# First graph's degrees in two column halves behind the transposes, roots in pairs; scores and two low halves between the residuals

## The chip, the cores and the metric

The kernel runs on the 8 cores of one Trainium2 chip. Every core computes two of 16 graphs on its own, with no traffic between cores. The metric is device time in microseconds (us) of the slowest core, so a core that is early gains nothing. In the text PE is the matrix engine, DVE the vector engine, ACT the scalar engine, POOL the general engine (GpSimd) and SP the engine that issues most transfers.

## The reference

Each graph has 512 nodes with 256 features and a dense adjacency of 512 x 512. Two layers follow one another, each with a residual and a layer norm:

```python
x = _layernorm(x + _L0_gnn_ref(x, adj, L0_gnn_kernel, L0_gnn_bias), axis=-1)
x = _layernorm(x + _L1_gnn_ref(x, adj, L1_gnn_Wv, L1_gnn_bv, L1_gnn_aw, L1_gnn_ab, L1_gnn_Wk, L1_gnn_bk), axis=-1)
```

The first layer is a graph convolution: `Ah = A + I`, `dh = rsqrt(row sums of Ah)`, `out = relu((dh Ah dh) X kernel + bias)`. The second is an attention over the graph: scores `sj`, `si` from `X @ Wv`, `e = leaky_relu(sj + si + ab)`, a transition matrix `A * exp(e)` normalised by rows, and `H = sum over k of T^k X Wk[k] + bk[k]` for k = 0, 1, 2, then relu.

## The kernel before

Nodes are cut into 4 blocks of 128 (index i for rows, j for the block summed over), features into 2 halves (f). Graphs are g = 0 and 1. Every engine runs one instruction list written out by hand in program order; an instruction waits for its semaphores, and everything behind it on that engine waits too.

The stages that the change touches, in order:

- `x @ kernel` on PE (`xk_hi_hi`, `xk_hi_lo`, `xk_lo_hi`), the product split in a high and a low half for accuracy.
- **Degrees** of graph 0: DVE sums two adjacency blocks at a time (`sum_pair`, L632, 512 columns), as the two halves of the adjacency land; PE multiplies the sums by a matrix of ones (`degrees`, L270, two matmuls of 512 columns into bank 4), which leaves every column sum in all rows; DVE picks the diagonal of each block (`pick_degrees`, L627, one masked reduce per block); POOL raises to the power -0.5 (`root_degrees`, L912, first block 0, then blocks 1 to 3 at once); ACT scales (`scale_xk`, L449, `xkd`), and PE aggregates (`aggregate`, L304). Between `degrees` and `aggregate` PE turns two blocks of x (`unturn_x`, L279) and makes the score weights (`score_weights`, L289).
- After the aggregation of graph 1, DVE makes per block the residual (`make_h0` L643, `make_r0` L653), its statistics (`row_stats` L659, `moments` L663) and variance plus epsilon (`add_eps` L667). POOL takes the root (`root` L923) and a shift (`make_shift` L930), ACT normalises (`norm_x1` L512) and PE transposes the result (`turn_x1` L316).
- Meanwhile PE makes V2 of graph 0 (`x1_w2`); two more columns of that product are the scores. DVE copies them out (`take_score` L677), ACT rounds V2 (`high_v2` L458, which waits for that block's score), DVE takes the remainder (`low_v2` L681).
- ACT then empties `x1_w10` of graph 0 (`take_u` L462), turns to graph 1 (`high_x1t` L454), and makes the leaky scores and exponentials of graph 0 (L474, L484).

Three waits on PE matter below: `turn_x1(1, 0)` needs two low halves of V2 (`v2_lo_done[0]` at 2), `turn_x1(1, 2)` needs the third low half and the third normalised block, and `x1_w10(1, 0)` writes a bank that the last `take_u(0, 3)` must have emptied (`u_taken[0]` at 4). On ACT, `norm_x1(1, 2)` stands ahead of `take_u(0, 0)` and all that follows.

Of the kernel before, what the change touches and what calls it, by code (L numbers as in the profile page):

```python
# [24 lines left out]
ALU = mybir.AluOpType  # L25
# [12 lines left out]
def graph_layers(nc, x, x_t, adj_t, kern, bias, w2, w1, w0, wv_t, small, bk, out):  # L38
    G, _, NB, F = x.shape
# [4 lines left out]


    XK_BANKS = (0, 1, 6, 7)
    DEG_BANK = 4
    SCORE_W_BANK = 5
    WARM_UP_BANK = 2
    AGG_BANKS = ((2, 3, 5, 2), (4, 5, 3, 0))  # L50
# [6 lines left out]
    with ExitStack() as ctx:  # L57
# [127 lines left out]
        def agg_ps(g, i):  # L185
            return bank[AGG_BANKS[g][i]][:, 0:F]

        def x_ps(i):
            return bank[AGG_BANKS[0][i]][:, F:2 * F]

# [41 lines left out]
        def _(pe):  # L232
# [28 lines left out]
                for i in range(NB):  # L261
                    pe.matmul(xk_ps(g, i), xt_hi[g][:, f, rows(i)], kern_lo[:, f, :], start=False, stop=False)

            def degrees(g, h, n):

                if g == 1:
                    pe.wait_ge(deg1_done[0], NB)
                pe.wait_ge(const_done, 5)
                pe.wait_ge(blocks_summed[g], h + 1 if g == 0 else 3)
                last = pe.matmul(bank[DEG_BANK][:, :], ones[:, :], block_sum[g][h], start=(h == 0),  # L270
                                 stop=(h == n - 1))
                if h == n - 1:
                    last.then_inc(deg_done[g], 1)

            def unturn_x(i):

                pe.wait_ge(const_done, 5)
                for f in range(FB):
                    pe.transpose(x_ps(i)[:, rows(f)], xt[0][:, f, rows(i)], ident[:, :])  # L279
# [12 lines left out]

            def aggregate(g, i, first=0, end=NB):

                if g == 0 and i >= 2 and first == 0:
                    pe.wait_ge(*((score_w_taken, 2) if i == 2 else (r0_done[0], 1)))
                if g == 1:
                    pe.wait_ge(*((deg1_done[1], NB), (h0_done[0], 3), (r0_done[0], 2), (xkd_done[1], 1))[i])
                pe.wait_ge(loop_added[g], i + 1)
                for j in range(first, end):  # L300
                    if i == 0:
                        pe.wait_ge(xkd_done[g], j + 1)
                    left = diag[g][:, i, :] if j == i else at[g][:, j, rows(i)]
                    last = pe.matmul(agg_ps(g, i), left, xkd[g][:, j, :], start=(j == 0), stop=(j == NB - 1))  # L304
                if end == NB:
                    last.then_inc(agg_done[g], 1)
# [87 lines left out]
            for g, f in ((0, 1), (1, 0), (1, 1)):  # L394
                xk_hi_hi(g, f)
                xk_hi_lo(g, f)
                xk_lo_hi(g, f)
            degrees(0, 0, 2)
            degrees(0, 1, 2)
            unturn_x(0)  # L400
            unturn_x(1)
            score_weights()
            aggregate(0, 0)
            aggregate(0, 1)
            aggregate(0, 2, 0, 2)
            degrees(1, 0, 1)
            aggregate(0, 2, 2, NB)
            aggregate(0, 3)
            aggregate(1, 0)
# [34 lines left out]
        def _(act):  # L444
# [7 lines left out]
            def high_x1t(g, h):  # L452
                act.wait_ge(turn_done[g], h + 1)
                act.activation(x1t_hi[g][:, :, columns(h)], turned(g, h), ACT.Copy).then_inc(x1t_hi_done[g], 1)  # L454
# [55 lines left out]
            def norm_x1(g, i):  # L510
                act.wait_ge(shift_done[0][g], i + 1)
                act.activation(x1[g][:, i, :], r0[g][:, i, :], ACT.Identity, scale=rstd[0][g][:, i:i + 1],  # L512
                               bias=shift[0][g][:, i:i + 1]).then_inc(x1_done[g], 1)
# [36 lines left out]
            norm_x1(0, 3)  # L550
            high_x1t(0, 0)
            high_x1t(0, 1)
            norm_x1(1, 0)
            norm_x1(1, 1)
            for i in range(NB):
                high_v2(0, i)
            norm_x1(1, 2)
            norm_x1(1, 3)
# [42 lines left out]
        def _(dve):  # L601
# [19 lines left out]

            def pick_degrees(g):

                dve.wait_ge(deg_done[g], 1)
                dve.wait_ge(const_done, 5)
                for i in range(NB):
                    dve.tensor_tensor_reduce(deg_terms[:, i, :], bank[DEG_BANK][:, rows(i)], ident[:, :], 1.0, 1.0,  # L627
                                             ALU.mult, ALU.add, deg1[g][:, i:i + 1]).then_inc(deg1_done[g], 1)

            def sum_pair(g, h):  # L630
                dve.wait_ge(ld_at[g][h], 16)
                dve.tensor_tensor(block_sum[g][h], at[g][:, 2 * h, :], at[g][:, 2 * h + 1, :], ALU.add)\  # L632
                   .then_inc(blocks_summed[g], 1)

            def sum_pairs(g):
                dve.wait_ge(blocks_summed[g], 2)
# [128 lines left out]
            low_xt(1, 0)  # L765
            low_xt(1, 1)
            sum_pair(0, 0)
            sum_pair(0, 1)
            pick_degrees(0)
            take_score_weights()  # L770
            sum_pair(1, 0)
# [30 lines left out]
            add_eps(0, 1, 0, 2)  # L802
            make_h0(1, 2)
            low_x1t(0, 1)
            make_r0(1, 2)
            row_stats(0, 1, 2)
            make_h0(1, 3)
            make_r0(1, 3)
            moments(0, 1, 2)
            row_stats(0, 1, 3)  # L810
            moments(0, 1, 3)
            add_eps(0, 1, 2, 2)
            take_score(0, 0)
            take_score(0, 1)
            take_score(0, 2)
            take_score(0, 3)
            sum_score_bias()
            source_scores(0)
            for i in range(NB):
                low_v2(0, i)  # L820
            low_x1t(1, 0)
            make_s(0, 0)
            low_x1t(1, 1)
# [84 lines left out]
        def _(pool):  # L908
# [64 lines left out]
            set_constants()  # L973
            for j in range(NB):
                add_loop(0, j)
            root_degrees(0, 0, 1)
            root_degrees(0, 1, 3)
            for j in range(NB):
                add_loop(1, j)
            root_degrees(1, 0, 2)  # L980
# [81 lines left out]
```

## Time and profile before

| | before |
| --- | --- |
| time, median of 3 runs (lowest to highest) | 83.27 us (82.75 to 83.87) |
| the profiled execution's own time | 83.38 us |
| its span on the slowest core (core 2); all cores | 81.6 us; 80.2 to 81.6 us |
| PE busy | 72.9 us (89%) |
| DVE, ACT, POOL busy | 57.4, 40.6, 35.0 us |
| chain that ended last: PE, DMA, DVE | 66%, 14%, 8% |

The profiled execution lies 0.11 us above the median. Its time is 1.78 us longer than its slowest core's span. Busy shares are means over the whole span; the chain of waits and the timeline say which engine holds up a given stage.

### The profile page before, as it was taken

Reading aid. Unit: us, or ns where it says so; the run is one execution under the profiler, and the core shown is the slowest. Engines: PE = TensorE matmul, PEld = TensorE weight load, DVE = VectorE, ACT = ScalarE, POOL = GpSimd, SP = SyncE. Lnnn points to the kernel's source line nnn. Section 1 sums busy time; section 2 is a strip of 40 time slices with the busy share of each in tenths; the row PEclk is TensorE's granted clock in tenths of the full one; section 3 lists DMA queues with packets and bytes.
Section 4 is the critical chain, followed back from the end, with each engine's and each line's share of the span. In section 5 each row is a group of like instructions: output and inputs, shape, how many; then the busy total and the mean of one; then the engine's idle time right before and its main releaser. Section 6 shows DMA issues by size and latency. Waiting matters only on the chain.

```text
span 81.6 us, 1444 instructions; the slowest of 8 cores (80.2 to 81.6 us)
## 1 busy us (share of the span) xinstructions
PE 72.9 (89%) x460; PEld 64.4 (79%) x460; DVE 57.4 (70%) x181; ACT 40.6 (50%) x83; POOL 35.0 (43%) x63
## 2 busy tenths in 40 slices
PE   2998997799999999999899999999999999999300
PEld 2877893578868888996788988799999999999200
DVE  2009571361979985998448399849999889999960
ACT  1505500043306935154999999999824330244310
POOL 4000052597009989844223330120900395875550
PEclk9999999999999999999999999999999999999995
DMA  0799999999990000000000000000000000000642
GB/s 15 238 148 310 271 259 95 356 213 201 358 358 17 4 0 0 0 0 0 0 0 16 0 0 0 0 0 0 8 0 0 0 0 0 4 8 0 257 163 94
DMA packets 3704, 6.92 MB, mean 85 GB/s; under 512 B 496, under 2 KB 1904, under 8 KB 3696
## 3 DMA queue, kind: packets, MB, share of 16 engines
q1 hardware_dynamic: 3408, 6.55, 28.5%
q10 hardware_dynamic: 288, 0.27, 1.1%
q8 instruction: 4, 0.07, 0.3%
q14 instruction: 4, 0.03, 0.1%
HBM read 5.77 MB, written 1.05 MB: 84 GB/s over the span
## 4 chain that ended last, share of the span: by engine, by line
PE 66%; DMA 14%; DVE 8%; POOL 2%; issue 2%; SPq 2%; POOLq 1%; ACT 1%; DVEq 0%; ACTq 0%
PE bank L304 17%; PE bank L236 15%; PE bank L238 15%; PE bank L237 15%; DMA at<-in_adj_t 14%; PE bank L270 3%; PE bank L316 2%; POOL dh L912 2%; DVE r L643 1%; SPq L207 1%; DVE r L653 1%; DVE y L632 1%; POOLq L57 1%; DVE v_lo L681 1%; DVE t_lo L672 1%
## 5 line engine op out<-in xcount | busy, mean ns | idle before, releaser
L937 POOL TENSOR_TENSOR u<-u,bias 128x256 f32<-128x256 f32 x8 | 6.5, 809 | 14.3 <-ACT u L462 14.2
L304 PE MATMUL bank<-u,at 128*128 128x256 f32 x48 | 11.8, 381 | 0.2 <-ACT u L449 0.2
L304 PEld LDWEIGHTS bank<-u,at 128*128 128x128 f32 x48 | 8.9, 190 | 1.7 <-ACT u L449 0.6
L923 POOL TENSOR_TENSOR rstd<-var_eps,minus_half 128x1 f32<-128x1 f32 (+1 forms) x12 | 7.3, 610 | 6.4 <-DVE var_eps L667 6.3
L918 POOL TENSOR_TENSOR r<-at,ident 128x128 f32<-128x128 f32 x8 | 4.9, 626 | 11.3 <-DMA at<-in_adj_t 11.3
L238 PE MATMUL bank<-r_hi,m_lo 128*128 128x256 f32 x32 | 9.1, 283 | 0.0
L237 PE MATMUL bank<-r_lo,m_hi 128*128 128x256 f32 x32 | 9.1, 283 | 0.0
L236 PE MATMUL bank<-r_hi,m_hi 128*128 128x256 f32 x32 | 9.0, 283 | 0.0
L236 PE MATMUL bank<-v_hi,m_hi 128*128 128x258 f32 x32 | 9.0, 283 | 0.0
L238 PE MATMUL bank<-v_hi,m_lo 128*128 128x258 f32 x32 | 9.0, 281 | 0.0
L237 PE MATMUL bank<-v_lo,m_hi 128*128 128x256 f32 x32 | 9.0, 280 | 0.0
L449 ACT ACTIVATE u<-bank,dh 128x256 f32<-128x256 f32 x8 | 3.2, 473 | 10.1 <-POOL dh L912 10.1
L692 DVE TENSOR_TENSOR at<-at,e_exp 128x512 f32<-128x512 f32 x8 | 5.5, 689 | 3.4 <-ACT e_exp L484 3.3
L507 ACT ACTIVATE y<-r,shift,rstd 128x256 f32<-128x256 f32 x6 | 3.4, 596 | 8.1 <-POOL shift L930 8.1
L659 DVE BATCH_NORM_STATS2 stats<-r 128x6 f32<-128x256 f32 x16 | 6.6, 424 | 0.1
L236 PE MATMUL bank<-w_hi,t_hi 128*128 128x512 f32 x16 | 6.6, 411 | 0.0
L512 ACT ACTIVATE x<-r,shift,rstd 128x256 f32<-128x256 f32 x8 | 4.4, 600 | 4.0 <-POOL shift L930 4.0
L237 PE MATMUL bank<-w_lo,t_hi 128*128 128x512 f32 x16 | 6.3, 396 | 0.0
L388 PE MATMUL bank<-warm_up 128*128 128x512 f32 x14 | 5.0, 530 | 1.4 <-DVE warm_up L753 1.4
L238 PE MATMUL bank<-w_hi,t_lo 128*128 128x512 f32 x16 | 6.3, 393 | 0.0
L696 DVE TENSOR_TENSOR m_lo<-at,m_hi 128x512 fp32r<-128x512 f32 x8 | 6.2, 803 | 0.1
L236 PEld LDWEIGHTS bank<-r_hi,m_hi 128*128 128x128 f32 x32 | 6.1, 192 | 0.0
(95 smaller groups left out, 200.8 us busy)
## 6 DMA issues: line engine op xcount, KB each, us to landing
at<-in_adj_t SPq DMA_DIRECT2D x4, 512.0 KB, 11.6
x<-in_x SPq DMA_DIRECT2D x3, 256.0 KB, 13.8
xt<-in_x_t SPq DMA_DIRECT2D x2, 256.0 KB, 5.6
xt<-in_x_t SPq DMA_DIRECT2D x1, 512.0 KB, 7.5
e_leaky<-in_w SPq DMA_DIRECT2D x2, 256.0 KB, 14.2
out<-y SPq DMA_DIRECT2D x1, 512.0 KB, 3.0
out<-y SPq DMA_DIRECT2D x4, 128.0 KB, 2.0
bk_rep<-in_bk SPq DMA_DIRECT2D x1, 384.0 KB, 11.8
```

The costliest lines, as they stand in the source:

```text
L236: pe.matmul(dst[:, 0:r_hi.shape[-1]], l_hi, r_hi, start=(start and n == 0), stop=False)
L237: pe.matmul(dst[:, 0:r_lo.shape[-1]], l_hi, r_lo, start=False, stop=False)
L238: last = pe.matmul(dst[:, 0:r_hi.shape[-1]], l_lo, r_hi, start=False, stop=(stop and n == len(terms) - 1))
L304: last = pe.matmul(agg_ps(g, i), left, xkd[g][:, j, :], start=(j == 0), stop=(j == NB - 1))
L388: pe.matmul(bank[WARM_UP_BANK][:, :], warm_up[:, 0:P], warm_up[:, :], start=True, stop=True)
L512: act.activation(x1[g][:, i, :], r0[g][:, i, :], ACT.Identity, scale=rstd[0][g][:, i:i + 1], bias=shift[0][g][:, i:i + 1]).then_inc(x1_don ...
L659: dve.bn_stats(stats[layer][g][:, i, :], src[:, i, :]).then_inc(stat_done[layer][g], 1)
L692: dve.tensor_tensor(at[g][:, j, :], at[g][:, j, :], e_exp[:, j, :], ALU.mult).then_inc(s_done[g], 1)
L696: dve.tensor_tensor(s_lo[g][:, j, :], at[g][:, j, :], s_hi[g][:, j, :].bitcast(F32), ALU.subtract)\
L918: pool.tensor_tensor(diag[g][:, j, :], at[g][:, j, rows(j)], ident[:, :], ALU.add)\
L923: pool.tensor_tensor(rstd[layer][g][:, i:i + n], var_eps[layer][g][:, i:i + n], minus_half[:, 0:n], ALU.pow).then_inc(rstd_done[layer][g], n)
L937: pool.tensor_tensor(u10[g][:, i, 1, :], u10[g][:, i, 1, :], bias1[:, :], ALU.add)\
```

## The change

Nothing is computed differently. The ones product of graph 0 is cut into two column halves (`degrees0(h, c)`: summand h, columns c), each half in a bank of its own (4 and 3), and it moves behind the two transposes. The second pair sum is cut the same way. The diagonal picks wait per half, and POOL roots blocks 0, 1 and then 2, 3. Later, DVE's score copies of graph 0 and its first two low halves move from behind `add_eps(0, 1, 2, 2)` to between the residuals of graph 1, and ACT's first `high_v2` moves ahead of `norm_x1(1, 0)`. No transfer and none of SP's list changes.

```diff
-    DEG_BANK = 4
+    DEG_BANKS = ((4, 3), (4, 4))
...
+            def degrees0(h, c):
+
                 pe.wait_ge(const_done, 5)
-                pe.wait_ge(blocks_summed[g], h + 1 if g == 0 else 3)
...
+                pe.wait_ge(blocks_summed[0], 1 if h == 0 else 2 + c)
+                last = pe.matmul(bank[DEG_BANKS[0][c]][:, 0:F], ones[:, :], block_sum[0][h][:, columns(c)],
+                                 start=(h == 0), stop=(h == 1))
+                if h == 1:
+                    last.then_inc(deg_done[0], 1)
...
-                if g == 0 and i >= 2 and first == 0:
-                    pe.wait_ge(*((score_w_taken, 2) if i == 2 else (r0_done[0], 1)))
+                if g == 0 and i >= 1 and first == 0:
+                    pe.wait_ge(*((deg1_done[0], NB), (score_w_taken, 2), (r0_done[0], 1))[i - 1])
...
-            degrees(0, 0, 2)
-            degrees(0, 1, 2)
             unturn_x(0)
             unturn_x(1)
+            for h in range(2):
+                for c in range(2):
+                    degrees0(h, c)
             score_weights()
...
             high_x1t(0, 1)
+            high_v2(0, 0)
             norm_x1(1, 0)
             norm_x1(1, 1)
-            for i in range(NB):
+            for i in range(1, NB):
                 high_v2(0, i)
...
+            def sum_pair_columns(c):
+                dve.wait_ge(ld_at[0][1], 16)
+                dve.tensor_tensor(block_sum[0][1][:, columns(c)], at[0][:, 2, columns(c)], at[0][:, 3, columns(c)],
+                                  ALU.add).then_inc(blocks_summed[0], 1)
...
             low_x1t(0, 1)
+            take_score(0, 0)
             make_r0(1, 2)
             row_stats(0, 1, 2)
+            take_score(0, 1)
             make_h0(1, 3)
             make_r0(1, 3)
+            take_score(0, 2)
             moments(0, 1, 2)
             row_stats(0, 1, 3)
+            take_score(0, 3)
+            low_v2(0, 0)
+            low_v2(0, 1)
             moments(0, 1, 3)
             add_eps(0, 1, 2, 2)
-            take_score(0, 0)
-            take_score(0, 1)
-            take_score(0, 2)
-            take_score(0, 3)
             sum_score_bias()
             source_scores(0)
-            for i in range(NB):
-                low_v2(0, i)
+            low_v2(0, 2)
+            low_v2(0, 3)
...
-            root_degrees(0, 0, 1)
-            root_degrees(0, 1, 3)
+            root_degrees(0, 0, 2)
+            root_degrees(0, 2, 2)
```

On PE, from the end of `x @ kernel` to the first aggregate, the order before was this (`y` is the pair sum, `xt` the features to be turned, `u_0` the scaled product):

```order
L270 MATMUL bank<-y,ones 128x512 x2
L279 MATMUL bank<-ident,xt 128x128 x4
L289 MATMUL bank<-vectors,e_exp 128x2 x4
L289 MATMUL bank<-vectors 128x2 x2
L304 MATMUL bank<-u_0,r_0 128x256
```

and this is the order of the changed kernel:

```order
L288 MATMUL bank<-ident,xt 128x128 x4
L272 MATMUL bank<-y,ones 128x256 x4
L298 MATMUL bank<-vectors,e_exp 128x2 x4
L298 MATMUL bank<-vectors 128x2 x2
L313 MATMUL bank<-u_0,r_0 128x256
```

The transposes went ahead of the ones product, which is now four matmuls of half the width. On DVE, the end of graph 1's residuals read so before (`r_1` the residual, `var_eps_1` what POOL roots, `v_lo` the low half of V2):

```order
L653 SCALAR_TENSOR_TENSOR r_1<-r_1,x_1 128x256 [waits ld_x_2,h0_done_1]
L663 BN_AGGR mean_var_1<-stats_1 128x2 [waits stat_done_0_1]
L659 BN_STATS stats_1<-r_1 128x6 [waits r0_done_1]
L663 BN_AGGR mean_var_1<-stats_1 128x2 [waits stat_done_0_1]
L667 TENSOR_SCALAR var_eps_1<-mean_var_1 128x2 [waits moment_done_0_1]
L677 COPY score<-bank 128x2 [waits xw2_done_0] x4
L749 SCALAR_TENSOR_TENSOR score_bias<-bv_dot,vectors 128x1 [waits ld_vectors,score_w_taken]
L687 TENSOR_SCALAR sj<-score,score_bias 128x4 [waits score_bias_done,score_done_0]
L681 TENSOR_TENSOR v_lo<-bank,v_hi 128x256 [waits v2_hi_done_0] x4
```

and in the changed kernel, from the same residual on:

```order
L670 SCALAR_TENSOR_TENSOR r_1<-r_1,x_1 128x256 [waits ld_x_2,h0_done_1]
L694 COPY score<-bank 128x2 [waits xw2_done_0]
L680 BN_AGGR mean_var_1<-stats_1 128x2 [waits stat_done_0_1]
L676 BN_STATS stats_1<-r_1 128x6 [waits r0_done_1]
L694 COPY score<-bank 128x2 [waits xw2_done_0]
L698 TENSOR_TENSOR v_lo<-bank,v_hi 128x256 [waits v2_hi_done_0] x2
L680 BN_AGGR mean_var_1<-stats_1 128x2 [waits stat_done_0_1]
L684 TENSOR_SCALAR var_eps_1<-mean_var_1 128x2 [waits moment_done_0_1]
L766 SCALAR_TENSOR_TENSOR score_bias<-bv_dot,vectors 128x1 [waits ld_vectors,score_w_taken]
L704 TENSOR_SCALAR sj<-score,score_bias 128x4 [waits score_bias_done,score_done_0]
L698 TENSOR_TENSOR v_lo<-bank,v_hi 128x256 [waits v2_hi_done_0] x2
```

Four score copies (two more stand just above this piece) and two low halves are now ahead of the variance. On ACT, what follows the two `t_hi` of graph 0 before:

```order
L512 ACTIVATE x_1<-r_1,shift_1,rstd_1 128x256 [waits shift_done_0_1] x2
L458 ACTIVATE v_hi<-bank 128x256 [waits score_done_0] x4
L512 ACTIVATE x_1<-r_1,shift_1,rstd_1 128x256 [waits shift_done_0_1] x2
L462 ACTIVATE u_0<-bank 128x512 [waits xw10_done_0]
L454 ACTIVATE t_hi<-bank 128x2x256 [waits turn_done_1]
```

and in the changed kernel:

```order
L468 ACTIVATE v_hi<-bank 128x256 [waits score_done_0]
L522 ACTIVATE x_1<-r_1,shift_1,rstd_1 128x256 [waits shift_done_0_1] x2
L468 ACTIVATE v_hi<-bank 128x256 [waits score_done_0] x3
L522 ACTIVATE x_1<-r_1,shift_1,rstd_1 128x256 [waits shift_done_0_1] x2
L472 ACTIVATE u_0<-bank 128x512 [waits xw10_done_0]
L464 ACTIVATE t_hi<-bank 128x2x256 [waits turn_done_1]
```

One `v_hi` moved ahead of the first normalisation; the second pair of normalisations still stands ahead of `u_0`.

## Rows read from the trace of the kernel before

**Rows 1.** Span and mean granted clock of core 1, from the list of cores
```profile
core 1: 81.1 us, clock 0.989
```
**Rows 2.** Waits of PE, core 2: who waited for whom, total us, times, longest
```profile
PE bank L270 <- DVE y L632: 1.0, 1, 1.0
PE bank L316 <- DVE v_lo L681: 0.4, 1, 0.4
```
**Rows 3.** Timeline of PE, core 2: start, us, what, [idle before, releaser]
```profile
14.77 1.10 PE L270 MATMUL bank<-y,ones 128*128 128x512 f32 x2 [0.97 <-DVE y L632]
...
16.14 0.95 PE L289 MATMUL bank<-vectors,e_exp 128*128 128x2 f32 x8
...
17.62 0.67 PE L304 MATMUL bank<-u,r 128*128 128x256 f32 x2
18.49 1.99 PE L304 MATMUL bank<-u,at 128*128 128x256 f32 x8 [0.20 <-ACT u L449]
```
**Rows 4.** Timeline of PE, core 1, the same stretch
```profile
13.48 1.88 PE L270 MATMUL bank<-y,ones 128*128 128x512 f32 x4
15.20 0.60 PE L279 MATMUL bank<-ident,xt 128*128 128x128 f32 x4
15.64 0.95 PE L289 MATMUL bank<-vectors,e_exp 128*128 128x2 f32 x8
...
17.99 0.48 PE L304 MATMUL bank<-u,at 128*128 128x256 f32 x1 [0.20 <-ACT u L449]
```
**Rows 5.** Timeline of DVE, core 2: second pair sum, first diagonal pick
```profile
13.93 0.69 DVE L632 TENSOR_TENSOR y<-at 128x512 f32<-128x512 f32 x1 [2.21 <-DMA at<-in_adj_t]
15.90 0.29 DVE L627 CUSTOM_DVE_ANT_0 deg_terms<-bank,ident 128x128 f32<-128x128 f32 x1 [1.28 <-PE bank L270]
...
16.12 0.28 DVE L627 CUSTOM_DVE_ANT_0 deg_terms<-bank,ident 128x128 f32<-128x128 f32 x1
```
**Rows 6.** Timelines of POOL and ACT, core 2: first roots, first scaling
```profile
16.35 1.52 POOL L912 TENSOR_TENSOR dh<-deg,minus_half 128x1 f32<-128x1 f32 x2 [1.00 <-DVE deg L627]
...
17.00 0.47 ACT L449 ACTIVATE u<-bank,dh 128x256 f32<-128x256 f32 x1 [6.69 <-POOL dh L912]
```
**Rows 7.** Groups by line and shape: busy us, mean ns of one, idle before
```profile
L912 POOL TENSOR_TENSOR dh<-deg,minus_half 128x2 f32<-128x2 f32 x2 | 1.4, 706 | 3.9 <-DVE deg L627 3.9
...
L619 DVE TENSOR_TENSOR kern_lo<-kern_raw,kern_hi 128x256 fp32r<-128x256 f32 x2 | 0.8, 418 | 0.0
```
**Rows 8.** Timeline of DVE, core 2, end of graph 1's residuals
```profile
37.22 0.18 DVE L663 BATCH_NORM_AGGREGATE mean_var<-stats 128x2 f32<-128x6 f32 x1
37.51 0.17 DVE L667 TENSOR_SCALAR var_eps<-mean_var 128x2 f32<-128x2 f32 x1
37.59 0.35 DVE L677 COPY score<-bank 128x2 f32<-128x2 f32 x4
37.86 0.21 DVE L749 SCALAR_TENSOR_TENSOR score_bias<-bv_dot,vectors 128x1 f32<-128x1 f32 x1
...
38.31 1.41 DVE L681 TENSOR_TENSOR v_lo<-bank,v_hi 128x256 fp32r<-128x256 f32 x4
```
**Rows 9.** Timeline of POOL, core 2: the shifts of graph 1's last two blocks
```profile
38.63 0.50 POOL L930 TENSOR_SCALAR shift<-mean_var,rstd 128x1 f32<-128x1 f32 x2
```
**Rows 10.** Timeline of ACT, core 2: normalisations, last emptying of graph 0
```profile
35.58 1.10 ACT L512 ACTIVATE x<-r,shift,rstd 128x256 f32<-128x256 f32 x2 [2.70 <-POOL shift L930]
...
38.93 1.09 ACT L512 ACTIVATE x<-r,shift,rstd 128x256 f32<-128x256 f32 x2
...
46.15 0.65 ACT L462 ACTIVATE u<-bank 128x512 f32<-128x512 f32 x1
```
**Rows 11.** Timeline of PE, core 2: turn of graph 1, x1_w10(1, 0)
```profile
39.11 0.66 PE L316 MATMUL bank<-ident,x 128*128 128x128 f32 x4 [0.42 <-DVE v_lo L681]
...
47.12 0.40 PE L236 MATMUL bank<-w_hi,t_hi 128*128 128x512 f32 x1
```
**Rows 12.** A stretch's busy us (x instructions): PE, PEld, DVE, ACT, POOL; clock, DMA, GB/s
```profile
44.00:50.00 6.00, 6.00 (x41) 5.44 (x40) 4.59 (x14) 6.00 (x15) 1.51 (x3) 1.00 0.00 1
```

More of the change, by code:

```diff
@@ L186, in agg_ps, with deg_ps @@
             return bank[AGG_BANKS[g][i]][:, 0:F]
+        def deg_ps(g, i):
+            b = bank[DEG_BANKS[g][i // 2]]
+            return b[:, rows(i % 2 if g == 0 else i)]
         def x_ps(i):
@@ L262, in xk_hi_lo, with degrees1 @@
                     pe.matmul(xk_ps(g, i), xt_hi[g][:, f, rows(i)], kern_lo[:, f, :], start=False, stop=False)
-            def degrees(g, h, n):
-                if g == 1:
-                    pe.wait_ge(deg1_done[0], NB)
+            def degrees0(h, c):
                 pe.wait_ge(const_done, 5)
-                pe.wait_ge(blocks_summed[g], h + 1 if g == 0 else 3)
[L270 to L273, printed above, removed]
+                pe.wait_ge(blocks_summed[0], 1 if h == 0 else 2 + c)
[3 more added lines that the diff above has]
+                    last.then_inc(deg_done[0], 1)
+            def degrees1():
+                pe.wait_ge(deg1_done[0], NB)
+                pe.wait_ge(blocks_summed[1], 3)
+                pe.matmul(bank[DEG_BANKS[1][0]][:, :], ones[:, :], block_sum[1][0], start=True, stop=True)\
+                  .then_inc(deg_done[1], 1)
             def unturn_x(i):
@@ L405, in _ @@
             aggregate(0, 2, 0, 2)
-            degrees(1, 0, 1)
+            degrees1()
             aggregate(0, 2, 2, NB)
@@ L622, in pick_degrees @@
             def pick_degrees(g):
-                dve.wait_ge(deg_done[g], 1)
                 dve.wait_ge(const_done, 5)
                 for i in range(NB):
-                    dve.tensor_tensor_reduce(deg_terms[:, i, :], bank[DEG_BANK][:, rows(i)], ident[:, :], 1.0, 1.0,
+                    if i % 2 == 0:
+                        dve.wait_ge(deg_done[g], 1 + (i // 2 if g == 0 else 0))
+                    dve.tensor_tensor_reduce(deg_terms[:, i, :], deg_ps(g, i), ident[:, :], 1.0, 1.0,
                                              ALU.mult, ALU.add, deg1[g][:, i:i + 1]).then_inc(deg1_done[g], 1)
@@ L767, in _ @@
             sum_pair(0, 0)
-            sum_pair(0, 1)
+            sum_pair_columns(0)
+            sum_pair_columns(1)
             pick_degrees(0)
```

## The prediction

> **What bounds it now.** I read the views in this order: the list of cores, PE's waits, PE's timeline on the core that ended last and on the next one, and then the timelines of whichever engine PE had waited for.
>
> The core that ended last is core 2, with a span of 81.6 us; core 1 follows at 81.1 [rows 1]. After its first product PE waits only three times: 0.97 us for a pair sum, 0.20 for a scaled block and 0.42 for a low half [rows 2, 3, 11]. From then on it works without a gap, and the chain is two thirds PE. So what PE gains at those three places should reach the end, as long as the engines that feed it come earlier too.
>
> The first wait is core 2's alone. There the second pair sum starts only when the adjacency lands, at 13.93 [rows 5]. Core 1 has all four ones matmuls back to back from 13.48 and no such wait [rows 4]. The other two waits both cores share. Later ACT has no room either: 6.00 of the 6.00 us from 44 to 50 are busy [rows 12].
>
> **First part, degrees.** A ones matmul of 512 columns takes 0.86 us (13.48 to 15.20 for 1024 columns in two matmuls, [rows 4]: 1.72 / 2), so one of 256 takes 0.43. PE's sum of work is the same before and after: two transposes, four halves, score weights.
>
> Core 2: the second pair sum comes in halves of 0.42 us, by the row of another difference of 256 columns [rows 7]. The first half ends at 13.93 + 0.42 = 14.35. Before, PE followed a sum by 0.15 us (14.77 after 13.93 + 0.69, [rows 3, 5]), so the half matmul starts at 14.50 and ends at 14.93. The first pick followed the ones product by 0.27 us (15.90 after 14.77 + 0.86): 15.20. The second pick is 0.22 later [rows 5], and POOL's root began 0.45 after the one pick it needed [rows 6], so the root of a pair begins at 15.20 + 0.22 + 0.45 = 15.87. On two columns it takes 0.71 us [rows 7], to 16.58. ACT follows 0.09 later and scales in 0.47, to 17.14; the second block is at most another 0.47 behind it, at 17.61. PE has the score weights done at 14.50 + 0.86 + 1.48 = 16.84 (1.48 is 16.14 to 17.62, [rows 3]). So the first aggregate starts with the first scaled block at about 17.20, 0.06 after it for the semaphore, and the second block is there 0.43 later when PE wants it. The matmul that began at 18.49 begins at **17.63: 0.86 us gained**.
>
> Core 1: nothing waited for a transfer, so the score weights still start at 15.64 and the first half product is ready at 15.64 - 0.43 = 15.21, where the whole was ready at 15.20 [rows 4]. Picks start as before, near 15.40. A root on a pair starts 0.22 later and is 0.15 longer, so the first scaled block comes 0.37 later; the second comes earlier, because it no longer waits for a second root. By the steps above the second matmul starts 0.66 + 0.71 + 0.09 + 0.47 + 0.06 + 0.43 = 2.42 us after the picks, at 17.82, where it was 17.99: **0.17 gained**. Bounds: 0 if the pair's root takes up all of it, 0.4 if the wait and the pipeline's bubble both go.
>
> So the first part takes 0.86 off the last core and 0.17 off the next. The extra instructions (two matmuls, a sum, two waits) are in these sums. A pair sum in halves costs DVE 0.84 for 0.69, under PE's work.
>
> **Second part, scores and low halves.** The gain: the second low half, which PE waited 0.42 us for, now lies ahead of the last moments, almost 1 us sooner. `turn_x1(1, 0)` then never waits.
>
> The price: in DVE's order four score copies and two low halves stand ahead of `add_eps(0, 1, 2, 2)`. Four copies take 0.27 us (37.59 to 37.86, [rows 8]), a low half 0.33 in a row of four (1.41 less the last one's 0.42, by three): 0.27 + 0.66 = 0.93. About 0.1 us of it fills the gap in which `moments` waited for its statistics. So the variance comes **0.83 us later**. Bounds: 0.5 if half of the copies vanish in gaps between dependent instructions; 1.4 if no two overlap (4 x 0.15 + 2 x 0.42; a copy is 0.35 less three steps of 0.067, [rows 8]).
>
> Behind the variance stand POOL's root and shifts, and behind these ACT's `norm_x1(1, 2)`. Before, the first shift ended about 38.9 and ACT began at 38.93 [rows 9, 10]: no slack. In the new order ACT is done with `high_v2` earlier and stands idle at `norm_x1(1, 2)` until about 39.76. Queued behind that instruction on ACT are `take_u(0, 0)`, `high_x1t(1, 0)`, the leaky scores, the exponentials and the other three `take_u`. It works through them without a gap, so `take_u(0, 3)` comes 0.83 later as well. Before, it ended at 46.15 + 0.65 = 46.80 [rows 10], and PE began `x1_w10(1, 0)`, which waits for it, at 47.12 [rows 11]: a slack of 0.32, or 0.27 with 0.05 for the semaphore. So PE loses 0.83 - 0.27 = **0.56 us** there, whatever it won before: even 0.42 earlier, it only waits longer at this place. ACT stays full to 50 and so does not catch up; PE, which follows it, cannot either.
>
> **Sum.** In spans: core 2 has 81.6 - 0.86 + 0.56 = 81.3, core 1 has 81.1 - 0.17 + 0.56 = 81.5. The last core is then core 1, and with the 1.78 us around the span the time is **83.3 us**, 0.1 under the profiled 83.38 and level with the median of 83.27. What the degrees win on the core that was late, the normalisations give back on all of them. With the bounds of the variance's delay (0.5 to 1.4) the loss on PE is 0.2 to 1.1, which makes 82.9 to 83.9.
>
> **Rivals.**
>
> *Both parts gain.* ACT keeps up: the variance comes so little later that `take_u(0, 3)` is still in time. For it speaks that DVE has gaps between dependent residual steps and that ACT, one `high_v2` lighter, gets to its queue sooner. Against it, the gap I can find is 0.1 us against 0.93 of inserted work. It decides below a delay of 0.27. Then core 1 has 81.1 - 0.17 - 0.42 = 80.5: 82.3 us.
>
> *Slower.* DVE itself stops at `low_v2(0, 1)`. That instruction waits for ACT's second `high_v2`, which stands behind `norm_x1(1, 0)` and `(1, 1)`, and these wait for POOL. The two normalisations are through at 36.68 [rows 10], a rounding of 256 columns takes no more than the scaling's 0.47 [rows 6]: ready at 37.15. DVE gets there a low half and the copies (0.33 + 0.27) after the last moments' old place, 37.22 [rows 8]: 37.8. If POOL or ACT is late by more than these 0.65 us, DVE stands with the last moments and the variance behind it, and every 0.1 us goes on to ACT's queue and PE. It ends above the time of before once the variance is over 1.0 late; at 1.4, core 1 has 81.1 - 0.17 + 1.4 - 0.27 = 82.1, or 83.9 us.
>
> *Small instructions in full.* Each of the four copies pays for its whole length and none overlaps: 4 x 0.15 = 0.60 rather than 0.27, so the variance is 1.16 late and the time 83.6. Rows 8 have four of 0.15 in 0.35 us, which speaks against it behind one another; between other instructions it is open. The Trainium skill states such a rule ("VectorE: DVE Perf Modes", the section on the TRN2 errata): a fixed cost per instruction lies open between instructions, so that many small ones pay it each; by its 120 cycles plus elements at 0.96 GHz four copies would be an estimated 0.51 us. The trace disagrees for copies in a row, at 0.27.
>
> **How the numbers follow.** The forecast has 0.55, the first rival 0.2, the slower one 0.15, the third 0.1. The predicted time is 83.3. The range runs from 82.2, just under the first rival's 82.3 (half of its 0.2 lies lower), to 84.0, which takes in half of the slower one's 0.15; alone, the forecast's is 82.9 to 83.9. Two per cent, about what a measurement here can tell from no change, is 1.7 us: under 81.6 or over 84.9. The first rival with core 1's upper bound of 0.4 and a whole turn of 0.6 comes near that (81.9), so faster has 0.06; slower needs a variance over 2 us late, 0.03; within has 0.91.
>
> **What would show it.** After: PE no longer waits 1.0 us at the ones product on any core, and the 0.42 at L316 is gone. ACT stands idle for over 1 us ahead of the second pair of normalisations, with POOL's shift as the releaser. A new wait of PE for `take_u` appears at graph 1's first `x1_w10`, 0.5 to 1 us long. If ACT's gap is there but PE doesn't wait, my slack was too small. If the variance is under 0.3 us late, the first rival holds. If another core is late by its transfers, the time moves by that and says nothing on these steps.

## The result, and the profile after

| | before | after |
| --- | --- | --- |
| time, median of 4 runs each, run in turn | 83.48 us (82.75 to 83.87) | 85.19 us (84.85 to 85.54) |
| ratio, with its 95% interval | | 1.0216 (1.0129 to 1.0302) |
| the profiled execution's own time | 83.38 us | 85.31 us |
| spans of its 8 cores | 80.2 to 81.6 us | 82.4 to 83.4 us |
| chain that ended last: PE, DVE | 66%, 8% | 49%, 15% |

The kernel became 2.2% slower (1.3 to 3.0% by the interval), at 85.19 us where 83.3 was forecast, with a range of 82.2 to 84.0. Cores 1 and 2 end last, at 83.4 us both, and the page of the profile takes core 1, which the forecast had as the last. So the comparisons below are made on core 1, against [rows 4] and the rows of before that are added here. In the executions of e9, e10 and e11 most cores showed a granted clock of about 0.83, those of the kernel before too (its median was 90.8 us), so their times are not used and only their cores above 0.98 are read.

First PE's waits on core 1 of the kernel after, in the columns of [rows 2].

```profile
PE bank L313 <- ACT u L459: 0.6, 1, 0.6
...
PE bank L240 <- ACT u L472: 0.5, 1, 0.5
PE bank L240 <- DVE t_lo L689: 0.5, 1, 0.5
```

The 0.4 at `turn_x1(1, 0)` [rows 2] is gone. Two waits were foreseen or known: for the scaled block (L459, 0.2 before, [rows 4]) and the new one for `take_u` (L472). The one for `t_lo`, DVE's low half of the first normalised blocks, was in no step of the forecast. DVE itself had become late by then. The chain of core 1 after says where (start, us, what):

```profile
25.73 0.49 DVE r L660
26.28 0.45 issue
26.74 0.49 DVE r L660
27.25 1.48 DVE r L670
28.73 0.66 DVE stats L676 x2
```

Before, the chain ran through PE's aggregates in this stretch. The pieces are the residuals of graph 0's last two blocks: L660 is `make_h0`, L670 `make_r0`. The timelines of DVE and, in the last row, of POOL show the same place, first core 1 before and then core 1 after.

```profile
25.17 0.48 DVE L643 SCALAR_TENSOR_TENSOR r<-bank,dh,bias 128x256 f32<-128x256 f32 x1
25.69 0.43 DVE L653 SCALAR_TENSOR_TENSOR r<-r,x 128x256 f32<-128x256 f32 x1
26.03 0.48 DVE L643 SCALAR_TENSOR_TENSOR r<-bank,dh,bias 128x256 f32<-128x256 f32 x1
26.55 0.42 DVE L653 SCALAR_TENSOR_TENSOR r<-r,x 128x256 f32<-128x256 f32 x1
...
26.63 1.48 POOL L952 TENSOR_TENSOR w2s_lo<-e_exp,w2s_hi 128x516 fp32r<-128x516 f32 x1
```

```profile
25.73 0.48 DVE L660 SCALAR_TENSOR_TENSOR r<-bank,dh,bias 128x256 f32<-128x256 f32 x1
26.25 0.43 DVE L670 SCALAR_TENSOR_TENSOR r<-r,x 128x256 f32<-128x256 f32 x1
26.74 0.48 DVE L660 SCALAR_TENSOR_TENSOR r<-bank,dh,bias 128x256 f32<-128x256 f32 x1
27.25 1.48 DVE L670 SCALAR_TENSOR_TENSOR r<-r,x 128x256 f32<-128x256 f32 x1
...
27.18 1.28 POOL L972 TENSOR_TENSOR w2s_lo<-e_exp,w2s_hi 128x516 fp32r<-128x516 f32 x1
```

Read the starts. Before, DVE's `make_r0(0, 3)` begins at 26.55 and POOL's `low_w2s`, an unrelated difference of two tiles in SBUF, at 26.63: DVE is first by 0.08 us, takes 0.42, and POOL takes 1.48. After, `make_h0(0, 3)` comes 0.49 us behind `make_r0(0, 2)` where it came 0.34 behind before (26.74 - 26.25 against 26.03 - 25.69). Those 0.15 us make POOL the first, by 0.07: now POOL takes 1.28 and DVE's instruction takes **1.48 instead of 0.42**, until 0.27 us after POOL's end (28.73 against 28.46). All eight cores show this pair of lengths, 1.48 to 1.49 and 1.28. DVE loses 0.15 + 1.06 = 1.21 us there. In the groups by line it is one of six that lifts the mean, first before and then after:

```profile
L653 DVE SCALAR_TENSOR_TENSOR r<-r,x 128x256 f32<-128x256 f32 x6 | 2.7, 450 | 0.1
```

```profile
L670 DVE SCALAR_TENSOR_TENSOR r<-r,x 128x256 f32<-128x256 f32 x6 | 3.8, 629 | 0.1
```

The Trainium skill has the rule for the second half of this ("SBUF — State Buffer", Who interferes with whom): a vector instruction with two inputs in SBUF and a GpSimd instruction that reads SBUF share one interface, the one that begins first has it to its end, and the other stands. The trace agrees: of DVE's operations on these rows only `r<-r,x` has two such tiles as inputs, and it alone is longer.

Where the rest went, on core 1 after: PE, DVE, POOL and ACT at the degrees (answers to [rows 3 to 6]),

```profile
13.89 0.60 PE L288 MATMUL bank<-ident,xt 128*128 128x128 f32 x4
14.32 1.89 PE L272 MATMUL bank<-y,ones 128*128 128x256 f32 x8
...
18.04 0.67 PE L313 MATMUL bank<-u,r 128*128 128x256 f32 x2 [0.59 <-ACT u L459]
18.55 1.67 PE L313 MATMUL bank<-u,at 128*128 128x256 f32 x7
...
15.93 0.29 DVE L639 CUSTOM_DVE_ANT_0 deg_terms<-bank,ident 128x128 f32<-128x128 f32 x1 [1.34 <-PE bank L272]
...
16.61 1.38 POOL L932 TENSOR_TENSOR dh<-deg,minus_half 128x2 f32<-128x2 f32 x2 [1.71 <-DVE deg L639]
...
17.42 1.57 ACT L459 ACTIVATE u<-bank,dh 128x256 f32<-128x256 f32 x4 [6.05 <-POOL dh L932]
```

and DVE's variance, POOL's shifts, ACT's normalisations and PE's two places at the end of graph 1's residuals (answers to [rows 8 to 11]):

```profile
35.28 0.47 DVE L660 SCALAR_TENSOR_TENSOR r<-bank,dh,bias 128x256 f32<-128x256 f32 x1
...
38.58 0.75 DVE L698 TENSOR_TENSOR v_lo<-bank,v_hi 128x256 fp32r<-128x256 f32 x2
...
39.52 0.17 DVE L684 TENSOR_SCALAR var_eps<-mean_var 128x2 f32<-128x2 f32 x1
...
40.64 0.50 POOL L950 TENSOR_SCALAR shift<-mean_var,rstd 128x1 f32<-128x1 f32 x2
...
40.94 1.10 ACT L522 ACTIVATE x<-r,shift,rstd 128x256 f32<-128x256 f32 x2 [1.85 <-POOL shift L950]
...
48.87 0.50 PE L240 MATMUL bank<-w_hi,t_hi 128*128 128x512 f32 x1 [0.52 <-ACT u L472]
...
50.37 0.60 PE L365 MATMUL bank<-ident,score 128*128 128x128 f32 x4
```

A ruler for all that follows: the time from PE's second aggregate (18.55; the rows `u,at`) to its transposes of graph 1's scores (50.37). It leaves out when the loads landed. After, it is 50.37 - 18.55 = **31.82 us**. Before, the transposes began at 48.03 on core 1 and the aggregate at 17.99 [rows 4]: **30.04** (30.03 on the lowest core). The row of before:

```profile
48.03 0.60 PE L356 MATMUL bank<-ident,score 128*128 128x128 f32 x4
```

From there to PE's last matmul every kernel of this study takes 27.7 to 27.8 us. Where cores differ, the lowest of them is given, since a late pair sum of graph 1 adds to it on single cores.

### The profile page after: what moved, and what is told of

It reads as the page before. It is cut to its first block, busy times and chain, and to the rows that moved or that the text cites. A ratio compares the mean times of both kernels' runs of the same rounds, so it can differ in the third digit from the quotient of the medians.

```text
span 83.4 us, 1456 instructions; the slowest of 8 cores (82.4 to 83.4 us)
## 1 busy us (share of the span) xinstructions
PE 74.3 (89%) x464; PEld 66.3 (80%) x464; DVE 59.1 (71%) x182; ACT 40.8 (49%) x83; POOL 34.7 (42%) x63
## 3 DMA queue, kind: packets, MB, share of 16 engines
HBM read 5.77 MB, written 1.05 MB: 82 GB/s over the span
## 4 chain that ended last, share of the span: by engine, by line
PE 49%; DVE 15%; ACT 11%; DMA 9%; issue 6%; POOL 4%; POOLq 1%; SPq 0%; DVEq 0%; ACTq 0%
PE bank L240 12%; PE bank L242 11%; PE bank L241 11%; DMA xt<-in_x_t 9%; PE bank L313 5%; DVE r L670 3%; ACT u L472 3%; DVE stats L676 3%; POOL rstd L943 2%; ACT x L522 2%; DVE r L660 2%; PE bank L253 2%; ACT e_leaky L484 2%; ACT t_hi L464 2%; PE bank L266 2%
## 5 line engine op out<-in xcount | busy, mean ns | idle before, releaser
L397 PE MATMUL bank<-warm_up 128*128 128x512 f32 x14 | 6.0, 614 | 1.4 <-DVE warm_up L770 1.4
L459 ACT ACTIVATE u<-bank,dh 128x256 f32<-128x256 f32 x8 | 3.1, 476 | 8.2 <-POOL dh L932 8.2
L397 PEld LDWEIGHTS bank<-warm_up 128*128 128x128 f32 x14 | 4.4, 326 | 2.6 <-DVE warm_up L770 1.4
```

Of the source, the lines that this page charges most:

```text
L397: pe.matmul(bank[WARM_UP_BANK][:, :], warm_up[:, 0:P], warm_up[:, :], start=True, stop=True)
```

## The experiments

Two questions were put first: how much each part of the change costs, and whether the collision of `make_r0(0, 3)` with POOL is a cause or an accident of one execution. Each ratio is against the kernel before, run in turn with it.

**e1: the first part alone.** The changed kernel with the second part's orders put back.

```diff
             low_x1t(0, 1)
-            take_score(0, 0)
             make_r0(1, 2)
...
             add_eps(0, 1, 2, 2)
+            take_score(0, 0)
...
+            take_score(0, 3)
             sum_score_bias()
```

> Only the first part of the change: ones product in column halves behind the transposes, roots in pairs; scores and low halves where they were before. Theory A (a collision): the second layer's small weights are split by POOL (w2s_lo) just ahead of DVE's make_r0(0, 3), which then stands until POOL is done; in the changed kernel that row took 1.48 us where it took 0.42 before, on every core, and this comes from the first part alone. Then that row is 1.4 to 1.5 us here too, DVE is 1.2 us late at graph 1's residuals, and the time is about 1.1 us over the kernel before: 84.5 us. Theory B (the second part's order alone costs the time): the row may be long but costs little, ACT's normalisations come as early as before, and the time is 83.3 to 83.6 us.

Ratio 1.0120 (1.0049 to 1.0191). `make_r0(0, 3)` takes 1.47 to 1.48 us on all cores and the ruler reads 31.24, 1.21 over before. The first part brings the collision along and its whole price.

**e2: the second part alone.** The kernel before with the changed orders of DVE and ACT only.

```diff
             low_x1t(0, 1)
+            take_score(0, 0)
             make_r0(1, 2)
...
+            take_score(0, 3)
+            low_v2(0, 0)
+            low_v2(0, 1)
             moments(0, 1, 3)
             add_eps(0, 1, 2, 2)
-            take_score(0, 0)
```

> Only the second part: the score copies and two low halves between the residuals, one high half on ACT earlier; degrees as before. Theory A: no collision (make_r0(0, 3) at 0.42 us), the variance 0.75 us later than before on DVE, ACT waits about 1.9 us for POOL's shift, PE waits 0.5 us at graph 1's first x1_w10, and the time is 0.5 us over before: 84.0 us. Theory B: nearly the whole loss, 85.0 us or more.

Ratio 1.0077 (1.0040 to 1.0115). There is no collision, and the ruler reads 30.60. Its core 7, ACT and PE:

```profile
38.10 1.09 ACT L512 ACTIVATE x<-r,shift,rstd 128x256 f32<-128x256 f32 x2 [1.85 <-POOL shift L933]
...
46.03 0.50 PE L236 MATMUL bank<-w_hi,t_hi 128*128 128x512 f32 x1 [0.54 <-ACT u L462]
```

ACT stands 1.85 us for the shift, and PE 0.54 for `take_u(0, 3)`. The ruler reads 0.57 over before, where the forecast had 0.56 for this part. And the parts add up: 1.21 + 0.57 = 1.78 = 31.82 - 30.04.

**e3: POOL's split earlier.** In the changed kernel `low_w2s` goes ahead of POOL's powers of graph 1's degrees.

```diff
+            low_w2s()
             root_degrees(1, 0, 2)
             root_degrees(1, 2, 2)
             root(0, 0, 0, 2)
             make_shift(0, 0, 0, 2)
-            low_w2s()
```

> The changed kernel with POOL's split of the small weights (w2s_lo) moved ahead of the roots of graph 1's degrees, where POOL stood idle for over 3 us. Theory A: make_r0(0, 3) is back to 0.42 us and the time falls by about 1.1 us to 84.0 to 84.2 us. Theory B: the time stays at 85.2 us, since the order of the second part is as in the change.

Ratio 1.0163 (1.0106 to 1.0219): unclear against the changed kernel's, and with a median of 85.21 us not the 84.0 to 84.2 that was expected. `make_r0(0, 3)` is back at 0.42 on all cores, the gap of 0.49 ahead of `make_h0(0, 3)` stays, and on four cores the ruler reads 30.9 to 31.1. On the others it reads 31.3 to 31.9. On cores 0 and 7 graph 1's adjacency landed late; on cores 3 and 4 the split met DVE's sums of graph 1. On core 3 that is a pair sum (first row; the second is POOL's split):

```profile
19.77 1.77 DVE L644 TENSOR_TENSOR y<-at 128x512 f32<-128x512 f32 x1
...
19.72 1.28 POOL L972 TENSOR_TENSOR w2s_lo<-e_exp,w2s_hi 128x516 fp32r<-128x516 f32 x1 [0.99 <-ACT w2s_hi L541]
```

POOL is first by 0.05 us, and a sum that takes 0.68 elsewhere takes 1.77, 1.09 more. It, too, has two inputs in SBUF.

**e4: the variance first.** In the changed kernel the last moments and `add_eps(0, 1, 2, 2)` go ahead of the two low halves.

```diff
-            low_v2(0, 0)
-            low_v2(0, 1)
             moments(0, 1, 3)
             add_eps(0, 1, 2, 2)
+            low_v2(0, 0)
+            low_v2(0, 1)
```

> The changed kernel with the last moments and the variance of graph 1 put back ahead of the two low halves; the four score copies stay between the residuals. Theory A: the collision stays (make_r0(0, 3) at 1.4 to 1.5 us); of the second part's 0.5 us most is gone, and the time falls by 0.5 us to about 84.7 us. Theory B: it falls by 1.5 us or more to 83.5 us.

Ratio 1.0197 (1.0140 to 1.0254), not to be told from the changed kernel's. The profile does show the move: ACT's `norm_x1(1, 2)` waits 1.30 us for POOL's shift on core 1 and not 1.85, and PE waits 0.3 for `take_u` and not 0.5. The ruler reads 31.28, so this place gives back 0.54 us, nearly all that the second part cost; the collision is still in it. It also prices the copies by themselves: with only them ahead, the variance comes 3.65 us behind `make_h0(1, 2)` (33.89 to 37.53 on core 1; 3.49 before), so four copies between other instructions cost 0.16.

**e5: one wait less.** This run asks where the 0.15 us come from by which `make_h0(0, 3)` is later behind `make_r0(0, 2)` than before. DVE's own wait instructions are in the trace too. Before (core 1), the wait behind `make_h0(0, 3)` is recorded 0.20 us after that operation's start, where 0.04 is usual; DVE is at work then and nothing shows. After, the wait of `make_h0(0, 3)` is recorded at 26.26, 0.01 after `make_r0(0, 2)` began, as usual, and the operation itself starts only at 26.74. Counted among the instructions of DVE that the trace records, waits of their own included, the pause lies between the 59th and the 60th in both kernels. The change put one instruction more ahead of it (a pair sum's second half), so the pause falls on another pair. If so, taking any one instruction away ahead of it must undo the collision.

```diff
-                dve.wait_ge(const_done, 5)
+                if g == 0:
+                    dve.wait_ge(const_done, 5)
```

> The changed kernel without one of DVE's waits: the picks of graph 1's degrees no longer wait for the constants, which were there long before, so DVE's list is one instruction shorter ahead of make_h0(0,3). Why: in both kernels DVE's own records show a pause of 0.16 us behind the same place of its list. Before, it lies behind make_h0(0,3), where DVE works anyway (its next wait is recorded 0.20 us after that operation's start, 0.04 elsewhere); after, the list is one instruction longer ahead of it, and the pause lies between the wait of make_h0(0,3) and the operation itself, where it shows: 0.49 us from make_r0(0,2) to make_h0(0,3) and not 0.34. Theory L (place in the list): the gap is 0.34 again, make_r0(0,3) begins 0.08 us ahead of POOL's low_w2s and takes 0.42 us, PE reaches graph 1's score transposes at 30.6 to 30.7 us from its second aggregate (31.82 before this edit), time 84.0 to 84.4. Rival W (the gap comes from what make_h0(0,3) waits for, PE's aggregate or a bank): the gap stays 0.49, make_r0(0,3) takes 1.48, time 85.2.

Ratio 1.0081 (1.0032 to 1.0129), ruler 30.48. Core 1, DVE and POOL:

```profile
24.72 0.43 DVE L671 SCALAR_TENSOR_TENSOR r<-r,x 128x256 f32<-128x256 f32 x1
25.06 0.48 DVE L661 SCALAR_TENSOR_TENSOR r<-bank,dh,bias 128x256 f32<-128x256 f32 x1
25.57 0.42 DVE L671 SCALAR_TENSOR_TENSOR r<-r,x 128x256 f32<-128x256 f32 x1
...
25.65 1.49 POOL L973 TENSOR_TENSOR w2s_lo<-e_exp,w2s_hi 128x516 fp32r<-128x516 f32 x1
```

The gap is 0.34 again, DVE is first by 0.08, and all eight cores have 0.42. What is left, 0.8%, is the second part's (e2: 0.77%).

**e6: one wait more, in the kernel before.** The counterpart: two semaphores that were done long before, which the build packs into one instruction, ahead of the picks of graph 1's degrees. Nothing else of the change is in it.

```diff
                 dve.wait_ge(const_done, 5)
+                if g == 1:
+                    dve.wait_ge(ld_bias0, 16)
+                    dve.wait_ge(ld_at[1][1], 16)
```

> The kernel before with one more instruction in DVE's list: a wait for two loads that landed long ago, ahead of the picks of graph 1's degrees; it computes nothing and changes no order. Theory L: the pause of 0.16 us moves to where it shows, make_h0(0,3) begins 0.49 us after make_r0(0,2), POOL's low_w2s is then first by 0.07 us, make_r0(0,3) takes 1.48 instead of 0.42, and the kernel before loses 1.0 to 1.3 us (84.5 to 84.8). Rival W: a fulfilled wait costs under 0.1 us and nothing else moves: 83.4 to 83.6, make_r0(0,3) 0.42. Rival N (the collision is there but DVE's lateness has slack before graph 1's first x1_w10): make_r0(0,3) 1.48 and a time within 0.4 us of before.

Ratio **1.0155** (1.0114 to 1.0197), ruler 31.24. Core 1, DVE and POOL:

```profile
25.22 0.42 DVE L656 SCALAR_TENSOR_TENSOR r<-r,x 128x256 f32<-128x256 f32 x1
25.72 0.48 DVE L646 SCALAR_TENSOR_TENSOR r<-bank,dh,bias 128x256 f32<-128x256 f32 x1
26.24 1.49 DVE L656 SCALAR_TENSOR_TENSOR r<-r,x 128x256 f32<-128x256 f32 x1
...
26.17 1.28 POOL L955 TENSOR_TENSOR w2s_lo<-e_exp,w2s_hi 128x516 fp32r<-128x516 f32 x1
```

A wait that never waits costs 1.2 us, by the same gap (25.72 - 25.22 = 0.50) and the same order of starts. Nothing in the column halves or pairs is needed for it. PE's waits on this core show where DVE's lateness reaches PE: the stop at `turn_x1(1, 0)`, where PE already waited for DVE before, is as long as it was [rows 2].

```profile
PE bank L316 <- DVE v_lo L684: 0.4, 1, 0.4
```

PE's transposes behind it come 21.83 us after its second aggregate, 20.62 before: 1.21 later, so no slack on the way takes anything off.

**e7: the first part without the collision.** e1's kernel without the first picks' wait for the constants. That takes one instruction from DVE's list and puts the wait for the degrees onto the pick itself, where it was before the change.

```diff
-                dve.wait_ge(const_done, 5)
+                if g == 1:
+                    dve.wait_ge(const_done, 5)
```

> The first part of the change alone (degrees in column halves, powers in pairs; residuals and scores as before), with the wait of graph 0's picks for the constants left out. That makes DVE's list one instruction shorter ahead of make_h0(0,3), as before the change, and puts the wait for the degrees on the first pick itself. Theory: without the collision the first part is worth little either way: make_r0(0,3) takes 0.42, the first pick begins 0.04 us after PE's product is done and not 0.14, PE's second aggregate comes within 0.15 us of before counted from the end of x @ kernel, time 83.3 to 83.7 (the first part alone had 84.96). Rival C (the column halves themselves cost, through PE's new stop at the scaled rows and the pair sums): still 0.4 us or more above before, 84.0 or more.

Ratio 0.9962 (0.9911 to 1.0013), ruler 30.01. So the first part by itself is worth about nothing here. From the end of x @ kernel to the second aggregate seven cores take 4.55 us, where the undisturbed cores of before take 4.50 and those of the changed kernel 4.66: the pick's separate wait cost 0.11.

**e8: POOL held back.** The other side of the collision: a short fill on POOL ahead of `low_w2s` in the changed kernel, with DVE's list as it is.

```diff
                 pool.wait_ge(w2s_hi_done, 1)
+                pool.memset(pause[:, :], 0.0)
```

> The changed kernel with a short POOL memset (128x256, some 0.25 us by the 0.14 of a 128x128) ahead of POOL's low_w2s; DVE's list is untouched. The gap of 0.49 us ahead of make_h0(0,3) must stay; DVE then reaches make_r0(0,3) some 0.15 us before POOL begins low_w2s. Theory: it is POOL's earlier start by 0.07 us that makes make_r0(0,3) long, so it takes 0.42 to 0.45 and the time falls to 84.0 to 84.5, with POOL's low_w2s later by 0.25 and nobody waiting for it. Rival (make_r0(0,3) is long because POOL's instruction overlaps it at all): still over 1 us, 85.2 or more.

Ratio 1.0098 (1.0054 to 1.0143), ruler 30.77. Core 1, DVE and POOL:

```profile
24.78 0.43 DVE L671 SCALAR_TENSOR_TENSOR r<-r,x 128x256 f32<-128x256 f32 x1
25.28 0.48 DVE L661 SCALAR_TENSOR_TENSOR r<-bank,dh,bias 128x256 f32<-128x256 f32 x1
25.80 0.42 DVE L671 SCALAR_TENSOR_TENSOR r<-r,x 128x256 f32<-128x256 f32 x1
...
25.69 0.31 POOL L973 MEMSET pause<- 128x256 f32 x1
25.97 1.40 POOL L974 TENSOR_TENSOR w2s_lo<-e_exp,w2s_hi 128x516 fp32r<-128x516 f32 x1
```

The gap of 0.50 stays, but with POOL's split 0.17 us behind it `make_r0(0, 3)` takes 0.42. More work on POOL made the changed kernel about a percent faster (1.0216 to 1.0098; 1.05 us by the ruler). What it has over e2's 30.60 is the gap, which is still there. The fill itself, which reads nothing, runs beside `make_r0(0, 3)` and doesn't lengthen it.

**e9: one wait more, in the changed kernel.** e6's two lines in the changed kernel.

> The changed kernel with one more instruction in DVE's list: a wait for two loads that landed long ago, ahead of the picks of graph 1's degrees. It computes nothing. Theory L (DVE pauses 0.16 us behind one place of its list, whatever stands there): with one instruction more than the changed kernel the place lies just behind make_r0(0,2), the next record is the wait of make_h0(0,3), and the pause is hidden under make_r0(0,2)'s own 0.42 us. So adding an instruction takes the collision away as well as dropping one did: gap 0.34, make_r0(0,3) 0.42, time 84.0 to 84.4. Rival (the more instructions ahead, the later make_h0(0,3)): gap 0.49 or more, make_r0(0,3) 1.48, 85.2 or more.

Six cores of its profile can be read. Core 2, DVE and POOL:

```profile
26.02 0.42 DVE L673 SCALAR_TENSOR_TENSOR r<-r,x 128x256 f32<-128x256 f32 x1
26.37 0.48 DVE L663 SCALAR_TENSOR_TENSOR r<-bank,dh,bias 128x256 f32<-128x256 f32 x1
26.88 0.42 DVE L673 SCALAR_TENSOR_TENSOR r<-r,x 128x256 f32<-128x256 f32 x1
...
26.95 1.49 POOL L975 TENSOR_TENSOR w2s_lo<-e_exp,w2s_hi 128x516 fp32r<-128x516 f32 x1
```

Gap 0.35, `make_r0(0, 3)` 0.42 and the ruler 30.64 on all six. Adding an instruction undid what adding one had done: what counts is which instructions stand on the two sides of the position, not that there are more ahead of it.

**e10 to e12: a version that takes what is left.** The first part without the collision (e7) and, of the second, only a swap that leaves the variance where it was; e11 has the swap alone.

```diff
+            low_v2(0, 0)
+            low_v2(0, 1)
             sum_score_bias()
             source_scores(0)
-            for i in range(NB):
-                low_v2(0, i)
+            low_v2(0, 2)
+            low_v2(0, 3)
```

> The first part as in the run without its spare wait (no collision), and of the second part only what needs no instruction ahead of the variance: graph 0's first two low halves of V2 are taken before the score bias and the source scores; the scores, the residuals, the moments and ScalarE's order stay as before. Theory: PE's 0.42 us stop at graph 1's first transposes shrinks by 0.16 (the first high half is only done 0.2 us after DVE is through with the scores), the variance is where it was, and PE's slack of 0.27 us at graph 1's first x1_w10 takes it: PE reaches graph 1's score transposes 29.85 us after its second aggregate (30.04 before), time 83.2 to 83.5, 0 to 0.3 us under before. Rival: the source scores, 0.75 us later, hold ScalarE's first leaky and with it graph 0's weights: no gain or a loss of up to 0.4 us.

> The kernel before with only that swap: graph 0's first two low halves of V2 before the score bias and the source scores. Theory: 0.16 us from PE's stop at graph 1's first transposes and nothing else: PE at graph 1's score transposes 29.85 to 29.9 us after its second aggregate (30.04), time 83.2 to 83.5 where before has 83.5 to 83.8. Rival: the later source scores hold ScalarE's first leaky: 30.04 or more.

> The same kernel as e10 (the first part without its spare wait, and graph 0's first two low halves ahead of the score bias and the source scores), timed again, since the cores ran at a lower granted clock in the runs of e9 to e11, the kernel before too. On e10's two undisturbed cores PE came to graph 1's score transposes 29.91 and 30.05 us after its second aggregate (30.04 before), with PE's stop for graph 0's low halves at 0.3 us instead of 0.42. Theory: 0.1 us from that stop on top of what the first part gave without the collision (ratio 0.996): ratio 0.990 to 0.998, 82.8 to 83.4 where before has 83.6. Rival: no gain from either, ratio 0.999 to 1.003.

e10's two cores that can be read have the ruler at 29.91 and 30.05; e11 has none and tells nothing. e12, the kernel of e10 again, has 29.90, with PE's stop at `turn_x1(1, 0)` down to 0.32, and a ratio of 0.9979 (0.9945 to 1.0014). The swap is worth the 0.1 us that its row shows. It is level with the kernel before, not faster by anything that was measured, and 2.3% under the changed kernel by the ratios (0.9979 / 1.0216).

## Why the prediction was wrong

**The second part held.** PE's 0.42 went. The variance came 0.75 us later behind `make_h0(1, 2)`, where 0.83 was forecast: 4.24 us (the distance from the first `r<-bank,dh,bias` of graph 1's last two blocks, 35.28, to `var_eps`, 39.52) against 3.49 (the same on core 1 before). ACT stood idle at `norm_x1(1, 2)` with POOL's shift as releaser, and PE lost what the slack didn't hold: in e2 0.57 by the ruler, 0.56 in the sum. That the two agree so closely is luck: 0.75 less 0.27 is 0.48, and in e2 `x1_w10(1, 0)` is 0.47 late (46.03 on core 7, whose second aggregate is at 16.93, so 29.10 against 28.63 before); about 0.1 more is lost behind the new stop, where PE's first matmul lasts 0.50 us and not 0.40 (the rows of e2, [rows 11]), a term that the sum didn't have. That slack of 0.27 held under a larger delay as well. In the changed kernel ACT's normalisation is 1.95 us later from the second aggregate (40.94 - 18.55 = 22.39, against 38.93 - 18.49 = 20.44 on core 2 before, [rows 3, 10]), and 1.95 - 0.27 = 1.68 is what PE's first `x1_w10` of graph 1 lost (48.87 - 18.55 = 30.32 against 47.12 - 18.49 = 28.63, [rows 11]: 1.69). So the signs that the prediction named for its second part were all in the profile, ACT's idle time, PE's new wait and the old one gone, and the time was still wrong: none of the signs looked at what the first part does to DVE.

**The step that failed** is the sentence in the first part that says: "The extra instructions (two matmuls, a sum, two waits) are in these sums." They were priced by what they last. The extra instruction on DVE moved a pause of 0.16 us from a hidden place to an open one, 12 us later in the program; that gave POOL the start by 0.07 us; and the loser of that race stands for 1.06. Its price was 1.21 us (e1, e6), more than twice the 0.56 of the second part. None of the rivals had it: "slower" looked for DVE's lateness at `low_v2(0, 1)`, 11 us further on, where DVE doesn't stop (two `v_lo` in 0.75 us, no idle time), and the small instructions that the third one priced at 0.60 cost 0.16 (e4).

**The first part's gain on an undisturbed core was mis-sized as well.** Forecast: 0.17 earlier. Measured: 0.15 later (18.55 - 13.89 = 4.66 from the end of x @ kernel; 17.99 - 13.48 = 4.51 before, [rows 4]). The root on a pair came as worked out, 0.68 behind the pick with ACT 0.81 behind it (0.66 and 0.80 in the sum). What was short: the first pick is 0.11 later against the score weights, by its wait (e7 has it back); the scaled block reaches PE 0.15 after its end (17.42 and the 0.47 of [rows 6] make 17.89, PE is at 18.04) and not 0.06; and PE's first product of the aggregate lasts 0.51, not 0.43.

**The gain of 0.86 on a core with a late adjacency came out smaller too.** In the profile after, no core waits 1.0 us for a pair sum of graph 0, as core 2 did [rows 2], but the loads also landed otherwise: core 1's x @ kernel ends at 13.89 instead of 13.48. Core 2 of e8, whose degrees are those of the changed kernel, did get its second half late; DVE's second pair sum and PE's second aggregate there:

```profile
14.27 1.02 DVE L650 TENSOR_TENSOR y<-at 128x256 f32<-128x256 f32 x2 [0.60 <-DMA at<-in_adj_t]
...
18.27 1.03 PE L314 MATMUL bank<-u,at 128*128 128x256 f32 x4
```

From the start of that sum to the aggregate it is 4.00 us, where before it was 4.56 (18.49 - 13.93, [rows 3, 5]) and the forecast 3.70: 0.56 gained, 0.30 short of the sum, about as much as on core 1 (0.32). No run shows how much of it a whole kernel would keep.

For the profiled executions, on core 1: 0.41 (loads) + 0.15 (first part) + 1.21 (collision) + 0.57 (second part) = 2.34 us, and the span grew from 81.1 [rows 1] to 83.4. Without the loads it is 1.93 us, 2.3% of 83.48, inside the measured interval. The collision is not the whole miss: without it (e5) the kernel is still 0.8% slower than before where the forecast had it level, since the first part gave nothing back for the second part's price.

What stays open is what DVE does in the pause. That it belongs to a position in the list is shown for this one place (e5, e6, e9), its cause is not.

## What to carry to other kernels

An instruction's price is not its length where DVE and POOL run side by side: look for places where a DVE operation with two inputs in SBUF and a POOL operation that reads SBUF begin close together on all cores alike (here 0.07 to 0.08 us apart), and count the pair as a switch that any small change can throw. Such a place is worth settling by order (the DVE operation's start well ahead, or POOL's instruction moved or held back, as in e8), and then looking again, since e3's moved instruction met another. Before a rearrangement is judged by its time, compare the mean length of each group of instructions that it didn't touch: here the mean of a group of six went from 0.45 to 0.63 us, by one of them.

## What the runs showed of the hardware

- Whether DVE or POOL begins first decides a collision: first by 0.08 us, DVE takes 0.42 and POOL 1.48; second by 0.07, DVE takes 1.48 and POOL 1.28. The loss isn't shared out: POOL gives 0.20 as the second, DVE 1.06. Beside POOL's fill, which only writes, DVE's operation kept its 0.42 (e8).
- DVE pauses 0.15 to 0.16 us at one position of its instruction list (between the 59th and the 60th that the trace records), whatever stands there; a wait for a semaphore that is long done counts as a position. In the profiles a packet of 8 KB in one of the two queues that the page of the profile calls "instruction" (q14) begins 0.6 to 1.0 us after the 60th of these instructions. The Trainium skill ("Runtime: NRT & Kernel Launch", Instruction fetch mechanics) has each engine fetch its list in blocks of 16 KiB by a queue of its own while it works, with the crossing mostly hidden. If the pause is such a crossing, which no run here tests, it was hidden before and open after; the packets seen in q14 are of 8 KB, and only those of the other queue (q8) are of 16.
- When the wait that ends last stands as an instruction of its own ahead of the operation, that operation reacts 0.1 us later: the first pick followed PE's product 0.11 us later than with the wait on itself (4.66 against 4.55, e7).
